# Two pre-norm decoder layers with routed feed-forwards on one core: planes cleared from SBUF, a shorter search round, later sums on GpSimd

## The chip, the cores and the metric

The kernel runs on one core of a Trainium2 chip. A core has TensorE (PE, matrix products; PEld is its weight load), VectorE (DVE), ScalarE (ACT), GpSimd (POOL) and SyncE (SP, which here only issues DMAs), 16 DMA engines that its queues share, an on-chip buffer SBUF and the matmul accumulator PSUM. Each engine takes its own instructions strictly in order and waits on semaphores. The metric is device microseconds of one execution; lower is better. Before the change three runs gave 1276.26, 1270.54 and 1273.44 us, median 1273.44 us.

## The reference

Four sequences of 512 tokens with 128 features pass two decoder layers. Each layer is self attention, cross attention to 77 context tokens, and a feed-forward with experts. Cut to what matters:

```python
def layernorm(x): return (x - mean(x)) / sqrt(var(x) + 1e-5)

def attn0(x):        # 16 heads of 8, rotary q and k, full (not causal) softmax
    q, k, v = x @ Wq.T, x @ Wk.T, x @ Wv.T
    q, k = rope(q, k)
    return (softmax(q @ k.T / sqrt(8)) @ v) @ Wo.T
def xattn0(ctx, x, mask): ...   # 16 heads, 77 keys, masked: -1e20 where mask == 0
def ffn0(x):         # "expert choice": the 4096 largest of 8 x 2048 scores, over all experts together
    scores = softmax(x @ gate.T).T               # 8 experts x 2048 tokens
    vals, idx = top_k(scores.reshape(-1), 4096)
    gate = zeros.at[idx // 2048, idx % 2048].add(vals)
    y = gelu(x @ W1[e] + b1[e]) @ W2[e] + b2[e]  # for every expert e
    return sum_e gate[e] * y[e] + gelu(x @ Ws1 + bs1) @ Ws2 + bs2
def attn1(x): ...    # 16 query heads, one shared key and value head of 8
def xattn1(x, ctx): ...                          # 8 heads of 64, with bias bo
def ffn1(x):         # top 2 of 8 experts for each token, weights renormalized, plus a shared MLP, plus x
    ...
x = x + attn0(layernorm(x)); x = x + xattn0(ctx, layernorm(x), mask); x = x + ffn0(layernorm(x))
x = x + attn1(layernorm(x)); x = x + xattn1(layernorm(x), ctx);       x = x + ffn1(layernorm(x))
```

## The kernel before, in words

The six blocks run one after another: SELF0, CROSS0, FFN0, SELF1, CROSS1, FFN1. `plan()` writes one list of steps, and each engine walks that list and emits its own part of each step, so a step's place in the list sets where it stands on every engine. Tokens are held as four batches of 512, `x` in SBUF as 128 partitions x 16 tiles x 128.

**Start.** SP loads x, constants, weights, writes the constant rows of the DRAM tensor `planes`, loads weight pack 1, and then (L864 to L866) clears three DRAM tensors `sums0..2` (2176 x 128 f32 each, 1088 KB): the source is one 512 byte row of zeros in DRAM, broadcast to 2176 rows. Behind these three DMAs on the same queue stand the stores that the first attention needs: the projection of q and k is split into a high and a low f16 half, stored to `planes` (L881), and loaded again in the layout of the heads as `qs` and `ks` (L901).

**Self attention** (`stream`, `self_attention`). The work is a stream of 16 units (batch b, head group g), each of 16 "max" matmuls (mx, whose row maxima DVE takes from PSUM, L1789) and 16 score matmuls with an exp on ACT (pt, L1190) and "pv" products (L1442). A lead of 22 maxes runs ahead of the first score; after 20 of them step mT turns the maxima around (L1398, L1400, and the copy to qm on ACT). After that each position of the stream holds one max and one score. Side work (normalizations, projections, outputs) is hung at positions of the stream by `chain`. In SELF0 the normalization of batches 1 to 3 is such side work. In SELF1 it is not: the steps `sum` and the normalization of batches 1 to 3 are merged into the lead (`later`), so that within the stream only the projections are left. Normalization of a batch is: `ln` on DVE (L1732, L1734, L1735), the power on POOL (rstd, L1028), `ln2` on DVE (xn, L1747), four transposes on PE, a copy on ACT and a subtraction on DVE (xl, L1754). POOL also turns the expert weights into f16 halves (`prepare`) at listed mT steps.

**FFN0.** Gate logits and softmax; then a search for the 4096th largest score, 15 rounds with two bits each (steps `bit`, `bsum`, `passed`): DVE makes three candidates (cand, L1869) out of the threshold thr, counts the scores above each (L1871), PE sums the counts over the partitions (L1647), DVE finds how many candidates pass (L1879), turns that into bits (L1882) and adds them to thr (L1883). `link` puts a wait behind an operation until it has ended. After each round one piece of the shared MLP is put in (an "up" or a "down" of its first matrices; a down is 12 matmuls, whose result DVE adds to x, L2114). Then come the lists of tokens for each of 39 tiles of 128 slots. For each tile POOL gathers the tokens (L1013), PE runs the expert, ACT scales by the gate (L1281), and POOL adds the rows into one of the three `sums` in DRAM (L1097, indirect DMA with an addition). Both are issued only after waits that their lists are known, `slots_known` and `targets_known`, counted in chunks of three tiles.

**After FFN0** SP loads the three sums of every batch (`back0`), and step `sum` adds them to x on DVE (L2081). CROSS1 and FFN1 follow; FFN1 is like FFN0, but stores rows without addition and needs no search.

## Time and profile before

| | |
|---|---|
| runs | 1276.26, 1270.54, 1273.44 us, median 1273.44 |
| the profiled execution | 1262.87 us, its span 1260.7 us |
| PE, DVE, ACT, POOL busy | 72%, 60%, 50%, 32% of the span |
| DMA | 105.23 MB, mean 83 GB/s |
| SELF0, first max to last mT | from 113.5 us |
| search of FFN0 | 504.7 to 553.6 us |
| routed tiles of FFN0 on POOL | to 700.1 us |
| first max of SELF1 | 727.3 us |
| end of the last addition | 1258 us |

The span begins with the first instruction and ends with the last. A timeline row gives start and length in us, then engine (SPq is the queue of SP: its length is the time that the issue took), line, operation, output<-input, a count where equal rows are merged, and in brackets how long the engine sat idle before it and what ended the wait. A window row gives for each engine its busy time, then the granted TensorE clock as a part of full speed (0.50 is 1.2 GHz, 1.00 is 2.4 GHz), the busy share of the DMA engines and the rate in GB/s.

### The profile page before, as it was taken

What the parts mean: (1) busy time and instruction counts of PE and PEld (TensorE: products, weight loads), DVE (VectorE), ACT (ScalarE), POOL (GpSimd) and SP (SyncE); (2) the same over time, 40 slices, a digit from 0 to 9 for tenths busy, and PEclk for the clock granted to TensorE, in tenths of its full rate; (3) what the DMA queues carried; (4) which work ended last, traced back from release to release, by engine and by line L of the source; (5) the groups of instructions that cost most, each with busy time, mean ns of one, the idle gap of its engine ahead of it and who ended that gap; (6) DMA issues with size and microseconds to landing.
All of it is one profiled execution on the core that took longest, in us unless ns stands there. A gap on an engine that the chain in (4) does not pass through costs nothing.

```text
span 1260.7 us, 23236 instructions
## 1 busy us (share of the span) xinstructions
PE 907.1 (72%) x7440; PEld 490.3 (39%) x7440; DVE 760.3 (60%) x1991; ACT 624.9 (50%) x1174; POOL 397.7 (32%) x442
## 2 busy tenths in 40 slices
PE   2003888898888897557878158989887889839973
PEld 0000222222224554346767012222222667628873
DVE  2003787978634455557763387877983665496544
ACT  1000576667576566103666117867776444425641
POOL 5000102504503333105888305321432000007773
PEclk7555798889799999557998558989998999868987
DMA  6764021212112220005988502311211000015886
GB/s 162 37 36 74 9 89 43 69 41 94 34 31 82 87 72 18 1 2 165 242 211 196 135 17 81 93 34 47 93 51 34 1 10 10 9 59 163 272 247 187
DMA packets 85944, 105.23 MB, mean 83 GB/s; under 512 B 12070, under 2 KB 58695, under 8 KB 85636
## 3 DMA queue, kind: packets, MB, share of 16 engines
q1 hardware_dynamic: 70388, 75.45, 23.0%
q0 software_dynamic: 15440, 28.29, 8.9%
q8 instruction: 65, 1.06, 0.4%
q14 instruction: 51, 0.42, 0.1%
HBM read 79.13 MB, written 28.44 MB: 85 GB/s over the span
## 4 chain that ended last, share of the span: by engine, by line
PE 40%; DVE 15%; issue 9%; DMA 5%; ACT 4%; POOL 4%; SPq 1%; POOLq 0%; DVEq 0%; ACTq 0%
PE pv L1442 6%; PE mx L1388 4%; DVE mneg L1789 3%; PE small L1418 2%; PE small L1316 2%; PE small L1318 2%; PE small L1317 2%; PE mx L1316 2%; PE mx L1318 1%; PE mx L1317 1%; DMA sums<-rope,target 1%; DVE xn L1747 1%; PE small L1477 1%; PE small L1629 1%; PE small L1449 1%
## 5 line engine op out<-in xcount | busy, mean ns | idle before, releaser
L1789 DVE TENSOR_REDUCE mneg<-mx 128x1 f16<-128x512 f32 x512 | 321.8, 686 | 164.3 <-PE mx L1388 162.0
L1190 ACT ACTIVATE pt<-small 128x512 f32<-128x512 f32 (+1 forms) x608 | 330.7, 598 | 177.4 <-PE small L1418 101.8
L1388 PE MATMUL mx<-ks,qs 32*128 32x512 f16 x512 | 137.6, 422 | 153.5 <-DMA qs<-planes 107.3
L1388 PEld LDWEIGHTS mx<-ks,qs 32*128 32x128 f16 x512 | 32.1, 92 | 333.7 <-issue 222.3
L1442 PE MATMUL pv<-pt,va 128*32 128x512 f32 x1024 | 151.4, 666 | 3.2 <-ACT pt L1190 3.0
L1028 POOL TENSOR_TENSOR rstd<-veps,minus_half 128x4 f32<-128x4 f32 x24 | 25.0, 1043 | 406.8 <-DVE veps L1735 406.8
L1418 PE MATMUL small<-qm,ks 32*128 32x512 f16 x512 | 127.2, 403 | 7.2 <-ACT pt L1190 7.1
L1013 POOL DMA_INDIRECT on<-tokens,source x78 | 79.4, 1018 | 94.3 <-issue 59.5
L1043 POOL TENSOR_TENSOR cl<-cf,ch 128x512 f16<-128x512 f32 (+1 forms) x21 | 23.9, 1136 | 172.3 <-ACT ch L1113 172.3
L1629 PE MATMUL small<-of_expert,b1r 128*128 128x128 f16 x312 | 72.4, 232 | 2.6 <-issue 1.3
L1113 ACT ACTIVATE qm<-small 128x512 f16<-128x512 f32 x32 | 19.7, 617 | 108.9 <-PE small L1400 108.9
L1266 ACT ACTIVATE va<-small 128x512 f32<-128x512 f32 x78 | 46.5, 596 | 53.6 <-PE small L1318 52.2
L1097 POOL DMA_INDIRECT sums<-rope,target x39 | 63.0, 1614 | 15.8 <-issue 10.0
L2067 DVE TENSOR_TENSOR va<-va 128x512 f16<-128x512 f32 x78 | 52.8, 686 | 8.7 <-ACT va L1113 8.7
L1784 DVE TENSOR_REDUCE mnegb<-mx 128x4 bf16<-128x308 f32 x64 | 29.7, 480 | 43.8 <-PE mx L1382 43.8
L1113 ACT ACTIVATE ch<-small 128x256 f16<-128x256 f32 (+1 forms) x40 | 14.9, 373 | 79.7 <-PE small L1614 79.5
L1318 PE MATMUL small<-ch,ks 128*128 128x128 f16 x208 | 48.8, 235 | 0.0
L1316 PE MATMUL small<-ch,ks 128*128 128x128 f16 x208 | 48.8, 235 | 0.0
L1317 PE MATMUL small<-cl,ks 128*128 128x128 f16 x208 | 48.8, 235 | 0.0
L1113 ACT ACTIVATE va<-va 128x512 f16<-128x512 f32 x78 | 48.3, 622 | 0.0
L1100 POOL DMA_INDIRECT routed<-rope,target x39 | 41.0, 1050 | 14.6 <-issue 8.5
L1418 PEld LDWEIGHTS small<-qm,ks 32*128 32x128 f16 x512 | 33.5, 94 | 30.4 <-issue 19.9
(354 smaller groups left out, 2286.4 us busy)
## 6 DMA issues: line engine op xcount, KB each, us to landing
ks<-halves SPq DMA_DIRECT2D x52, 256.0 KB
qs<-halves SPq DMA_DIRECT2D x52, 256.0 KB
w1f<-halves SPq DMA_DIRECT2D x26, 256.0 KB
w2f<-halves SPq DMA_DIRECT2D x26, 256.0 KB, 3.5
qs<-planes SPq DMA_DIRECT2D x48, 128.0 KB, 2.2
planes<-ch SPq DMA_DIRECT2D x40, 128.0 KB, 2.3
w1f<-in_w POOLq DMA_DIRECT2D x18, 256.0 KB, 3.0
w2f<-in_w POOLq DMA_DIRECT2D x18, 256.0 KB, 3.1
```

The source lines that it names most:

```text
L1013: eng.indirect_dma_start(gathered[:, to, 0:n], None, rows[:, :], bass.IndirectOffsetOnAxis(ap=source[:, i:i + 1], axis=0))\
L1097: eng.indirect_dma_start(sums[i % NSUM][:, :], at_row, ry[:, k % NY, :], None, compute_op=ALU.add)\
L1113: return eng.activation(out, in_, ACT.Copy)
L1190: eng.activation(pt[0:rows, t % NPT, :], small[0:rows, score_bank[u], :], ACT.Exp, scale=scale)\
L1316: mm(out, lh, rh, start=start, stop=False)
L1317: mm(out, lh, rl, start=False, stop=False)
L1318: return mm(out, ll, rh, start=False, stop=stop)
L1388: mm(mx[:, u % NMX, :], qs[r, slot_of[ph, n], tile(qt)], ks[r, ks_slot[ph, n], :], start=True, stop=True)\
L1418: mm(small[:, score_bank[u], :], ks[r, ks_slot[ph, n], tile(kt)], qm[r, n % 2, :], start=True, stop=True)\
L1442: last = mm(out, vals, pt[:, t, :], start=kt == 0, stop=kt == QT - 1)
L1629: mm(out, b1r[:, tile(ft)], of_expert[:, i:i + 1].to_broadcast([P, P]), start=True, stop=False)
L1789: eng.tensor_reduce(mneg[:, n % 2, qt, r:r + 1], mx[:, u % NMX, :], AX.X, ALU.max, negate=True)\
```

## The change

Four edits.

1. **Clearing.** The three DMAs from the zero row go. POOL sets 128 x 2048 words of `on` to zero behind its other first memsets. SP writes each `sums` tensor from there with two DMAs: 128 runs of 8 KB, and 128 rows of 512 bytes. They stand behind steps mT 8, 10 and 13 of SELF0.
2. **Search.** The candidates of the next round are made directly out of the bits and the old threshold, so the update of thr no longer stands between them. The piece of shared MLP stands between `bit` and `bsum` instead of behind `passed`.
3. **Sums.** The sums of batches 1 to 3 and their normalizations leave the lead of SELF1 and are hung in its stream, as in SELF0 (the sum one position after the start of the batch's chain, ln six later). The addition is done by POOL, each of its three operations after the one before.
4. **Waits.** POOL waits for `slots_known` and `targets_known` once per chunk, and for `helper_filled` only at each second gather.

```diff
@@ self_attention
-            return (list(zip((1, 4, 5), norm(ph, b))) if ph == SELF0 else []) + [(3, x) for x in self_project(ph, b)]
+            first = [] if ph == SELF0 else [(1, (("sum", b), 0))]
+            return first + list(zip((1 if ph == SELF0 else 6, 4, 5), norm(ph, b))) + [(3, x) for x in self_project(ph, b)]
@@ ffn
                 put("bit", k)
-                put("bsum", k, h=1)
-                put("passed", k)
                 for x in shared[:1]:
                     put(*x)
                 shared = shared[1:]
+                put("bsum", k, h=1)
+                put("passed", k)
@@ plan
-    later = [x for b in range(1, B) for x in [(("sum", b), 0)] + norm(SELF1, b)]
-    run(merge(self_head(SELF1) + self1_lead, later, 2))
+    run(self_head(SELF1) + self1_lead)
@@ sync
+        zeros = on_words[:, 4 * S:4 * S + NT * D]
-            for k in range(NSUM):
-                zero_row = a["zq"][0, 0:2 * D].bitcast(F32).partition_broadcast(NT * P + P)
-                sp.dma_start(sums[k], zero_row).then_inc(sem("sums_cleared"), 16)
+            CLEAR_AT = {("mT", SELF0, 8): 0, ("mT", SELF0, 10): 1, ("mT", SELF0, 13): 2}
+            def clear(k):
+                sp.wait_ge(sem("zeros_set"), 1)
+                sp.dma_start(sums[k][0:NT * P].rearrange("(p r) d -> p (r d)", p=P), zeros).then_inc(sem("sums_cleared"), 16)
+                sp.dma_start(sums[k][NT * P:NT * P + P], zeros[:, 0:D]).then_inc(sem("sums_cleared"), 16)
+                if key in CLEAR_AT:
+                    clear(CLEAR_AT[key])
@@ gpsimd
-                pool.wait_ge(sem("slots_known"), i // CHUNK + 1 if ph == FFN0 else CHUNKS + 1)
+                if i % CHUNK == 0 if ph == FFN0 else i == 0:
+                    pool.wait_ge(sem("slots_known"), i // CHUNK + 1 if ph == FFN0 else CHUNKS + 1)
+                        eng.memset(zeros, 0.0).then_inc(sem("zeros_set"), 1)
+                if kind == "sum" and args[0]:
+                    b, = args
+                    xb = x[:, b * QT:(b + 1) * QT, :]
+                    pool.wait_ge(sem("mx_read"), dve_emptied(at["rdown", FFN0, TILES - 1]["mx"]))
+                    pool.wait_ge(sem("biased"), B)
+                    for k in range(NSUM):
+                        pool.wait_ge(sem(f"back0_loaded{b}{k}"), 16)
+                        eng.tensor_tensor(xb, xb, back0[b][:, k], ALU.add).then_inc(sem(f"sums_added{b}"), 1)
+                        pool.wait_ge(sem(f"sums_added{b}"), k + 1)
-                    pool.wait_ge(sem("targets_known"), i // CHUNK + 1 if ph == FFN0 else CHUNKS + 1)
+                    if i % CHUNK == 0 if ph == FFN0 else i == 0:
+                        pool.wait_ge(sem("targets_known"), i // CHUNK + 1 if ph == FFN0 else CHUNKS + 1)
-                        if i + AHEAD >= NG:
+                        if i + AHEAD >= NG and (i + AHEAD - NG) % 2 == 0:
@@ vector
-                    link(eng.tensor_tensor(cand[:], cst(f"or{k}").bitcast(I32), thr[:].to_broadcast([P, 3]), ALU.bitwise_or))
+                    if k == BITS[0]:
+                        link(eng.tensor_copy(cand[:], cst(f"or{k}").bitcast(I32)))
-                    link(eng.tensor_tensor(thr[:], thr[:], inc[:], ALU.bitwise_or))
+                    if k:
+                        link(eng.scalar_tensor_tensor(cand[:], cst(f"or{k - 2}").bitcast(I32), inc[:], thr[:].to_broadcast([P, 3]),
+                                                      ALU.bitwise_or, ALU.bitwise_or))
+                    link(eng.tensor_tensor(thr[:], thr[:], inc[:], ALU.bitwise_or), k == 0)
...
```

The queue of SP at the start, before: `sums<-in_zq` are the three clears, `planes<-ch` and `planes<-cl` the stores of the first projections, `ks` and `qs` the loads that the first max waits for.

```order
L841 DMA wf<-in_pack 128x700
L866 DMA sums<-in_zq 2176x128 x3
L881 DMA planes<-ch 16x8x512 x2
L881 DMA planes<-cl 16x8x512
L881 DMA planes<-ch 16x8x512
```

The same queue in the changed kernel, at the start and then, behind the line of dots, at the second clear, between the last store of the batch 3 projections and the next loads of head groups:

```order
L842 DMA wf<-in_pack 128x700
L886 DMA planes<-ch 16x8x512 x2
L886 DMA planes<-cl 16x8x512
...
L886 DMA planes<-ch 16x8x512
L869 DMA sums<-on 128x2048
L870 DMA sums<-on 128x128
```

Nothing now stands between the weight pack and the first stores; each clear is a pair of DMAs in the middle of SELF0.

DVE in the search, one round with a down, before: cand, three counts, passed, inc, thr, and then the addition of the down.

```order
L1869 TENSOR_TENSOR cand<-const,thr 128x3
L1871 TENSOR_SCALAR t,part<-pr,cand 128x128 x3
L1879 TENSOR_SCALAR passed,left<-small 128x3
L1882 TENSOR_SCALAR inc<-left 128x1
L1883 TENSOR_TENSOR thr<-thr,inc 128x1
L2114 TENSOR_TENSOR x<-mx,x 128x128
```

The same in the changed kernel:

```order
L1891 TENSOR_SCALAR t,part<-pr,cand 128x128 x3
L2137 TENSOR_TENSOR x<-mx,x 128x128
L1899 TENSOR_SCALAR passed,left<-small 128x3
L1902 TENSOR_SCALAR inc<-left 128x1
L1904 SCALAR_TENSOR_TENSOR cand<-const,inc,thr 128x3
L1906 TENSOR_TENSOR thr<-thr,inc 128x1
```

The addition of the down moved from behind thr to between the counts and passed, where DVE waits for PE; cand moved ahead of thr.

DVE at the head of SELF1, before, from the sum of batch 0 on (`x<-x,cross`, `x<-x,on` are the additions of a sum, `mneg` the row maxima):

```order
L2081 TENSOR_TENSOR x<-x,cross 128x512 x3
L1732 BN_STATS stats<-x 128x6 x4
L1734 BN_AGGR mv<-stats 128x2 x4
L1735 TENSOR_SCALAR veps<-mv 128x4
L1747 TENSOR_SCALAR xn<-x,mv,rstd 128x128 x4
L1789 TENSOR_REDUCE mneg<-mx 128x1 x2
L1754 TENSOR_TENSOR xl<-small,xh 128x512
L1789 TENSOR_REDUCE mneg<-mx 128x1 x2
L2081 TENSOR_TENSOR x<-x,on 128x512 x3
L1789 TENSOR_REDUCE mneg<-mx 128x1 x2
```

and in the changed kernel:

```order
L2103 TENSOR_TENSOR x<-x,cross 128x512 x3
L1751 BN_STATS stats<-x 128x6 x4
L1753 BN_AGGR mv<-stats 128x2 x4
L1754 TENSOR_SCALAR veps<-mv 128x4
L1766 TENSOR_SCALAR xn<-x,mv,rstd 128x128 x4
L1773 TENSOR_TENSOR xl<-small,xh 128x512
L1808 TENSOR_REDUCE mneg<-mx 128x1 x30
L1751 BN_STATS stats<-x 128x6 x4
```

Thirty maxima now stand in a row; the additions of the later batches are gone from DVE and the normalization of batch 1 comes behind them.

## Rows read from the trace of the kernel before

**Rows 1.** Windows: from:to length, busy time of engines, PEclk, DMA share, GB/s.

```profile
17.00:113.50 96.50, 0.00 (x0) 0.00 (x0) 0.35 (x1) 1.11 (x2) 6.67 (x11) 0.51 0.63 46
...
520.00:560.00 40.00, 22.09 (x143) 17.92 (x143) 20.50 (x130) 1.86 (x4) 3.42 (x3) 0.50 0.01 1
...
600.00:650.00 50.00, 40.37 (x616) 36.62 (x615) 38.45 (x150) 32.63 (x74) 40.55 (x32) 1.00 0.91 236
```

**Rows 2.** Timeline of the start, all engines: start us, us, instruction, idle before.

```profile
13.85 41.59 SPq L866 DMA_DIRECT2D sums<-in_zq  x3
...
18.09 1.15 POOL L1043 TENSOR_TENSOR cl<-cf,ch 128x512 f16<-128x512 f32 x1 [1.56 <-ACT ch L1113]
...
55.49 37.03 SPq L881 DMA_DIRECT2D planes<-ch  x2
...
113.51 0.80 PE L1388 MATMUL mx<-ks,qs 32*128 32x512 f16 x3 [97.08 <-DMA qs<-planes]
```

**Rows 3.** DMA issues of the first 110 us: KB each, median us to landing.

```profile
sums<-in_zq SPq DMA_DIRECT2D x3, 1088.0 KB, 64.2
```

**Rows 4.** Timeline of the head of SELF1: last half, first max.

```profile
720.16 1.15 POOL L1043 TENSOR_TENSOR cl<-cf,ch 128x512 f16<-128x512 f32 x1 [1.43 <-ACT ch L1113]
...
727.33 0.68 PE L1388 MATMUL mx<-ks,qs 32*128 32x512 f16 x2 [9.63 <-DMA qs<-planes]
```

**Rows 5.** Timeline of ACT: copies qm of units 0 and 12, SELF0, then SELF1.

```profile
126.14 0.60 ACT L1113 ACTIVATE qm<-small 128x512 f16<-128x512 f32 x1 [107.64 <-PE small L1400]
...
308.94 0.63 ACT L1113 ACTIVATE qm<-small 128x512 f16<-128x512 f32 x1
...
752.41 0.60 ACT L1113 ACTIVATE qm<-small 128x512 f16<-128x512 f32 x1 [0.91 <-PE small L1400]
...
914.90 0.63 ACT L1113 ACTIVATE qm<-small 128x512 f16<-128x512 f32 x1
```

**Rows 6.** Timeline of the search, DVE and PE: first rounds, last round.

```profile
504.68 0.16 DVE L1869 TENSOR_TENSOR cand<-const,thr 128x3 int32<-128x3 int32 x1
...
505.81 0.59 PE L1647 MATMUL small<-part,ones 128*128 128x3 f32 x2 [3.63 <-DVE t L1871]
...
508.17 0.59 PE L1647 MATMUL small<-part,ones 128*128 128x3 f32 x2 [0.46 <-DVE t L1871]
...
550.24 0.15 DVE L1869 TENSOR_TENSOR cand<-const,thr 128x3 int32<-128x3 int32 x1
...
552.94 0.31 PE L1318 MATMUL mx<-w2h,cross 128*128 128x128 f16 x1
...
553.57 0.28 DVE L1887 TENSOR_SCALAR t<-pr,thr 128x128 f32<-128x128 f32 x1
```

**Rows 7.** Timeline of PE: the first turn of the maxima, in SELF0 and SELF1.

```profile
125.07 0.61 PE L1398 MATMUL small<-qs,const 128*128 128x512 f16 x1
...
751.34 0.61 PE L1398 MATMUL small<-qs,const 128*128 128x512 f16 x1
```

**Rows 8.** Timeline of DVE in SELF0: normalization of batch 1, one rotary operation.

```profile
129.07 0.86 DVE L1732 BATCH_NORM_STATS2 stats<-x 128x6 f32<-128x128 f32 x4
...
132.86 1.11 DVE L1747 TENSOR_SCALAR xn<-x,mv,rstd 128x128 f32<-128x128 f32 x4
...
141.13 0.69 DVE L1754 TENSOR_TENSOR xl<-small,xh 128x512 f16<-128x512 f32 x1 [1.41 <-ACT xh L1113]
...
157.71 0.69 DVE L1777 TENSOR_TENSOR cf<-rope 128x512 f32<-128x512 f32 x1
```

**Rows 9.** Timeline of DVE and POOL, a normalization beside POOL's subtractions.

```profile
495.82 3.66 DVE L1747 TENSOR_SCALAR xn<-x,mv,rstd 128x128 f32<-128x128 f32 x4 [0.70 <-POOL rstd L1028]
...
496.87 2.26 POOL L792 TENSOR_TENSOR on<-pt,on 128x512 f16<-128x512 f32 x2
```

**Rows 10.** Timeline of POOL: a gather of the first twelve, a later gather.

```profile
577.56 0.94 POOL L1013 DMA_INDIRECT on<-tokens,source  x1 [0.30 <-issue]
...
640.41 0.99 POOL L1013 DMA_INDIRECT on<-tokens,source  x1 [0.30 <-PE small L1593]
```

16 lines of the change are left out of this document (8 added, 8 removed).

## The prediction, written before the changed kernel ran

> **What bounds the kernel now.** I read the 40 slices of the page first, then windows over every stretch where PE was low, then the timeline of those stretches, and the chain of waits for the order of stages. No engine bounds the whole. Three stretches stand out. From 17 to 113.5 us no engine works: PE 0.00, POOL 6.67 us of 96.50, while the DMA engines are 63% busy at a mere 46 GB/s [rows 1]. The timeline says why: the last half of k is ready at 18.09 + 1.15 = 19.24 us, but SP is stuck issuing the three clears for 41.59 us, its next two stores take another 37.03 us to issue, and the first max starts at 113.51 us, after PE idled 97.08 us for a DMA [rows 2]. One clear takes 64.2 us to land [rows 3]. The second is the search, where PE has 22.09 busy us in 40 and the clock is at its lower level, 0.50 or 1.2 GHz [rows 1]. The third is the lead of SELF1, in which DVE does normalizations while PE waits.
>
> **Edit 1, the start.** With the clears gone, what is late next is the path that was always there: last half of k, stores, loads, first max. The trace holds that path without clears, at the head of SELF1: the half ends at 720.16 + 1.15 = 721.31 and the first max starts at 727.33, 6.02 us later [rows 4]. So the first max comes at 19.24 + 6.02 = 25.3 us, and the gain is 113.51 - 25.3 = 88.2 us. Everything behind it shifts by that, since in those 96.5 us nobody worked ahead. The zeros' memset on POOL is hidden: POOL has 90 us of nothing there now, and about 15 us of nothing after the shift.
>
> The cost comes in the new place. Each clear moves 1.09 MB. At the 236 GB/s that the routed tiles reach [rows 1] that is 4.6 us; at 46 GB/s, the rate of the old ones, 24 us. What queues behind it is the load of head groups two units ahead, so it has two units of cover. A unit takes (914.90 - 752.41)/12 = 13.5 us in SELF1 and 15.2 us in SELF0 [rows 5], so the cover is 30 us less a few for stores and loads. POOL's weight loads also pass the same engines; POOL has idle time there. I take 0 for the price; its ends are 0 and, at 46 GB/s with everything behind late by what a 24 us clear leaves uncovered plus the weight loads, about 10 us for each of three, 30 us.
>
> The old clears were 512 byte packets. The Trainium skill ("DMA: Bandwidth & Descriptors", section "Why small descriptors are slow (HBM only)") gives a packet a fixed overhead of about 3 cycles beside its beats, which for 512 bytes is an estimate of under 20%. By that rule packet size is not what made 46 GB/s, and 8 KB runs alone would not mend it; what is left is the one row that all packets read, or something on the write side. The trace cannot tell the two apart, and this is why the slow clear is a rival below.
>
> **Edit 2, the search.** 15 rounds take 553.57 - 504.68 = 48.9 us [rows 6]. A round with a down takes 553.57 - 550.24 = 3.33 us, because DVE adds the down's result before the next candidates, and the down starts on PE only behind the sum of counts; its last matmul ends at 552.94 + 0.31 = 553.25. A round with an up, where DVE does not wait for PE, takes 508.17 - 505.81 = 2.36 us [rows 6]. After the change the down runs while DVE counts, and the addition fills the time in which DVE waits for PE's sum, which is 0.59 us and more. The down needs about 1.4 us on PE (0.45 us behind the sum's start until 553.25) and a round has over 2, so PE does not become the bound. So every round is the 2.36 us one, less one linked operation of 0.16 us with its gap, plus an unlinked one: about 2.25 us. The last up also waits for its gelu, some 0.5 us once. 15 x 2.25 + 0.7 = 34.5 us; the gain is 14.4 us. The search is on the path: lists, gathers and tiles come behind it. Ends: 0 if the chain finds another wait, and 18 us if PE, busier, is granted 2.4 GHz and the sum shortens by 0.2 us a round.
>
> **Edit 3, the lead of SELF1.** From first max to the first turn of the maxima SELF1 takes 751.34 - 727.33 = 24.0 us, SELF0, whose lead holds maxes alone, 125.07 - 113.51 = 11.6 us [rows 2, 4, 7]. The changed lead is SELF0's: gain 12.4 us. The normalizations now cost inside the stream. What that is worth I read from the two streams over the same twelve units: SELF0 308.94 - 126.14 = 182.8 us with the normalizations inside, SELF1 914.90 - 752.41 = 162.5 us without [rows 5]. The 20.3 us between them pay for three normalizations and three times the rotary work. DVE's part of a normalization is 0.86 + 1.11 + 0.69 = 2.66 us, of the rotary work six operations of 0.69 = 4.1 us [rows 8]. Shared by that, normalizations cost 20.3 x 2.66/6.8 = 8 us. Ends 0 and 20.3. Net gain 4.4 us.
>
> POOL does the nine additions, about 1.15 us each as its other two-input operations of this size [rows 4]; batch 1's come right behind the last half of k, long before ln asks for them. Batch 2's stand behind two weight preparations and should be ready a few us before ln; batch 3's have time. The first weight preparation, 13 us, now stands ahead of batch 1's halves, so those come later, but they are asked for only after two more units. I take 0 for all of it.
>
> One row warns about POOL beside DVE: the four xn take 3.66 us with POOL's two subtractions of 2.26 us beside them, against 1.11 us alone [rows 8, 9]. If each of the nine additions held DVE up for its length it would be 9 x 1.15 = 10.4 us. But where they now stand DVE mostly reads maxima out of PSUM. The Trainium skill ("SBUF — State Buffer", section "SBUF: two separate sides") states the rule: a DVE operation that has two SBUF inputs or runs in a two-port mode and a GpSimd operation lock one another out for a whole instruction. The xn row agrees, 3.66 against 1.11 us. By that rule a normalization that meets an addition is late and one that meets none is not.
>
> **Edit 4, fewer waits.** A gather with one wait takes 0.94 us after a gap of 0.30, one with two waits 0.99 after the same 0.30 [rows 10]. So a wait that is met costs 0.05 us at most and the gap is not its doing. POOL is what paces the tiles of FFN0, 40.55 us of 50 [rows 1], so what it saves counts: 27 tiles at up to 0.1 us is 2.7 us; I take 0.5. If the gap of 0.30 went wherever no wait is left (some 17 gathers), it would be 5.
>
> **Sum.** 88.2 + 14.4 + 4.4 + 0.5 = 107.5 us. The profiled execution took 1262.87 us (span 1260.7), so its like comes to 1155.4 us. It lay 10.6 us under the median of the runs, 1273.44. Whether that difference remains depends on where it arose: if in the slow clears it is gone. I keep half of it: 1155.4 + 5.3 = 1160.7, rounded to 1161 us.
>
> **Rivals.**
> A. *The clears stay slow.* For: the packet rule above, and 46 GB/s with no named cause. Against: stores of halves and out go fast elsewhere. Time: 1161 + 10 to 30, say 1181.
> B. *Moved work costs its full price.* SELF1's stream comes out like SELF0's whole difference, 20.3 instead of 8, or POOL's additions lock DVE, 10.4. For: rows 9. Against: PSUM reads. Time 1161 + 12 = 1173.
> C. *The search speeds up the clock.* PE busy all the round is granted 2.4 GHz, and the sum, and perhaps the list steps behind it, shorten: 1161 - 5 = 1156.
> D. *Slower.* Place: SP's queue in SELF0. If each clear again takes 64.2 us to land [rows 3] and holds every load behind it, it exceeds the cover of 25 us by 39; stores and loads of each of three are late, and then the preparations for FFN0: from (107.5/3) + 25 = 61 us per clear on, the change loses. At 64.2 it is 1161 + 3 x 39 = 1278.
> E. *The change does not free the start.* If the stores to planes are slow by themselves, the first max comes at perhaps 60 us: 1161 + 35 = 1196. Against: the same stores in SELF1 need 6 us to first max [rows 4].
>
> **Chances.** Forecast (with its scatter) 65%, B 14%, C 10%, A 7%, E 2%, D 1%, others 1%. The time is that of the forecast, 1161 us. The range has to hold the offset of the runs (0 to 10.6), B and C whole, and the lower half of A: 1146 to 1182 us. What a measurement can tell from no change is about 0.5%, 6 us. All but D and what I cannot name are faster by more than that: faster 0.98, same 0.01, slower 0.01.
>
> **What would show it.** First max near 25 us with no `sums` ahead of it; each `sums<-on` landing in about 5 to 8 us; search from first candidates to choose near 34.5 us with rounds of 2.25; SELF1 from first max to first turn near 12 us and twelve units of about 170 us; POOL's gaps still 0.30. I am wrong if the first max is later than 35 us, if PE waits in SELF0 for qs or ks, if DVE waits for PE in the search for more than the sum of counts, or if ln of SELF1 waits for POOL.

## The result, and the profile after

Four executions of the changed kernel took 1175.16, 1177.58, 1184.66 and 1172.84 us, median 1176.4. The kernel before stands at 1274.85 us beside it, the median of four. The ratio is 0.9228, with the interval 0.9157 to 0.9299: 98 us faster. Run again in the experiments, the ratio was 0.9192 (0.9129 to 0.9255). Forecast were 1161 us and a range of 1146 to 1182: the time lies in the range, 15 us above the forecast. Medians here are of all executions of a kernel, ratios compare only its fast ones, those within 1.5% of its fastest.

The profiled execution of after took 1175.16 us, span 1173.0; of before it was 1262.87, span 1260.7. These two differ by 87.7 us, less than the medians do, and one question below is why.

The head of the page of the changed kernel:

```profile
PE 926.5 (79%) x7440; PEld 490.6 (42%) x7440; DVE 755.8 (64%) x1982; ACT 625.9 (53%) x1174; POOL 414.2 (35%) x452
```

PE was busy 907.1 us before and is 926.5 now, for the same number of matmuls, DVE 760.3 before. Work was not added to PE; as the windows below show, more of it ran at the lower clock.

**The start.** Timeline of the changed kernel, the queue of SP and the engines, until the first max:

```profile
16.13 1.22 SPq L886 DMA_DIRECT2D planes<-ch  x2
...
17.67 1.15 POOL L1051 TENSOR_TENSOR cl<-cf,ch 128x512 f16<-128x512 f32 x1 [1.57 <-ACT ch L1132]
...
24.92 0.80 PE L1407 MATMUL mx<-ks,qs 32*128 32x512 f16 x3 [8.91 <-DMA qs<-planes]
```

The stores, which stood 41.59 us behind the clears' issue and took 37.03 us themselves [rows 2], now take 1.22 us at once. The last half is ready at 18.82, the first max 6.10 us later; the first max moved from 113.51 to 24.92, 88.6 us. POOL's memset of the zeros (1.82 us) starts at 21.05, in time that POOL has. The clears in their new place, by the view of one line:

```profile
L869 SPq DMA_DIRECT2D sums<-on x3: 422/422/587, 136.8 to 213.3; - x3
...
DMA to landing us min/median/max: 4.2/4.4/5.3
```

Issued in 0.4 to 0.6 us, landed in 4.2 to 5.3, against 64.2 [rows 3].

**The search** runs from the first cand at 422.39 to the last scan at 459.68: 37.3 us, before 48.9 [rows 6].

**The head of SELF1**, DVE and ACT. Twenty maxima now stand in a row:

```profile
636.24 12.05 DVE L1808 TENSOR_REDUCE mneg<-mx 128x1 f16<-128x512 f32 x20 [13.67 <-PE mx L1407]
...
648.23 0.60 ACT L1132 ACTIVATE qm<-small 128x512 f16<-128x512 f32 x1 [20.08 <-PE small L1419]
```

The first max is at 635.60. From it to the first qm is 12.6 us; before it was 752.41 - 727.33 = 25.1 [rows 4, 5].

**The streams.** Windows of the changed kernel, from qm 0 to qm 12 and from there to qm 15, first of SELF0, then of SELF1. The columns are those of [rows 1]: PE, PEld, DVE, ACT, POOL, clock, DMA share, GB/s.

```profile
37.54:222.73 185.19, 162.03 (x974) 45.73 (x976) 152.54 (x306) 125.02 (x231) 48.10 (x60) 0.86 0.23 75
222.73:275.50 52.77, 44.96 (x255) 12.61 (x251) 34.89 (x66) 32.34 (x66) 16.56 (x28) 0.74 0.08 26
648.23:819.12 170.89, 154.28 (x956) 44.34 (x958) 140.01 (x287) 124.50 (x237) 62.12 (x81) 0.89 0.20 64
819.12:865.86 46.74, 41.21 (x235) 11.15 (x231) 32.77 (x66) 29.74 (x57) 19.92 (x29) 0.78 0.17 57
```

The same windows of the kernel before:

```profile
126.14:308.94 182.80, 159.81 (x974) 45.81 (x976) 152.34 (x306) 124.99 (x231) 48.11 (x60) 0.87 0.18 58
308.94:358.23 49.29, 41.01 (x255) 12.09 (x251) 34.69 (x66) 32.13 (x67) 16.55 (x28) 0.83 0.08 28
752.41:914.90 162.49, 144.86 (x944) 41.62 (x947) 132.44 (x246) 122.32 (x233) 53.45 (x74) 0.93 0.22 68
914.90:954.09 39.19, 34.16 (x235) 10.51 (x231) 32.50 (x66) 29.47 (x57) 15.80 (x24) 1.00 0.16 55
```

The reader is to compare the fourth rows. They hold nearly the same work, DVE 32.8 against 32.5 us, yet the one takes 46.74 us at 0.78, the other 39.19 at 1.00. Such differences add up to what the profiles hide: 2.4 + 3.5 us in SELF0, 7.5 in the end of SELF1, and part of the 8.4 in the twelve units of SELF1.

Where the 87.7 us between the profiles went: start -88.6, SELF0 +5.9, search -11.6, FFN0's scatters and what lies around them +2.7 (from the end of the search to SELF1's first max, profiles of kernels with the same lists and tiles take 173.8 to 177.5 us, so this is within what single executions scatter), lead of SELF1 -12.5, its twelve units +8.4, its last units +7.5, the rest +0.5.

### The profile page after: what moved, and what is told of

Same layout as the page of the kernel before. It is cut to its first block, busy times and chain, and to the rows that moved or that the text cites. A ratio compares the mean times of both kernels' runs of the same rounds, so it can differ in the third digit from the quotient of the medians.

```text
span 1173.0 us, 23152 instructions
## 1 busy us (share of the span) xinstructions
PE 926.5 (79%) x7440; PEld 490.6 (42%) x7440; DVE 755.8 (64%) x1982; ACT 625.9 (53%) x1174; POOL 414.2 (35%) x452
## 4 chain that ended last, share of the span: by engine, by line
PE 43%; DVE 16%; issue 9%; DMA 6%; POOL 5%; ACT 4%; SPq 1%; POOLq 0%; DVEq 0%; ACTq 0%
PE pv L1461 7%; PE mx L1407 5%; DVE mneg L1808 3%; PE small L1437 3%; PE small L1335 2%; PE small L1337 2%; PE small L1336 2%; DMA ks<-halves 1%; PE small L1648 1%; PE small L1496 1%; PE small L1468 1%; DVE stats L1751 1%; PE mx L1556 1%; PE mx L1335 1%; DVE xn L1766 1%
## 5 line engine op out<-in xcount | busy, mean ns | idle before, releaser
L1407 PE MATMUL mx<-ks,qs 32*128 32x512 f16 x512 | 143.9, 440 | 56.0 <-DVE mneg L1808 34.6
L1461 PE MATMUL pv<-pt,va 128*32 128x512 f32 x1024 | 159.7, 700 | 2.6 <-ACT pt L1209 2.3
L1036 POOL TENSOR_TENSOR rstd<-veps,minus_half 128x4 f32<-128x4 f32 x24 | 25.1, 1044 | 328.7 <-DVE veps L1754 328.7
L1437 PE MATMUL small<-qm,ks 32*128 32x512 f16 x512 | 132.3, 421 | 7.5 <-ACT pt L1209 7.5
L1285 ACT ACTIVATE va<-small 128x512 f32<-128x512 f32 x78 | 46.6, 597 | 55.1 <-PE small L1337 51.4
L2090 DVE TENSOR_TENSOR va<-va 128x512 f16<-128x512 f32 x78 | 52.8, 687 | 8.8 <-ACT va L1132 8.8
L1335 PE MATMUL small<-ch,ks 128*128 128x128 f16 x208 | 48.9, 235 | 0.0
L1336 PE MATMUL small<-cl,ks 128*128 128x128 f16 x208 | 48.9, 235 | 0.0
L1348 PE MATMUL small<-const,xn 128*128 128x128 f32 x96 | 19.6, 339 | 35.8 <-DVE xn L1766 34.8
L1119 POOL DMA_INDIRECT routed<-rope,target x39 | 41.8, 1073 | 14.4 <-issue 9.1
```

Source lines behind the costliest of these rows:

```text
L1335: mm(out, lh, rh, start=start, stop=False)
L1336: mm(out, lh, rl, start=False, stop=False)
L1407: mm(mx[:, u % NMX, :], qs[r, slot_of[ph, n], tile(qt)], ks[r, ks_slot[ph, n], :], start=True, stop=True)\
L1437: mm(small[:, score_bank[u], :], ks[r, ks_slot[ph, n], tile(kt)], qm[r, n % 2, :], start=True, stop=True)\
L1461: last = mm(out, vals, pt[:, t, :], start=kt == 0, stop=kt == QT - 1)
```

## The experiments

Four theories had to be told apart: why the old clears were slow (row, packet size, place), what each edit is worth by itself, what the search lost against the forecast, and whether the longer stream of SELF1 comes from the normalizations in it, from GpSimd, or from the clock.

A table of the stages in the profiles, in us, helps to read them all. S0 and S1 are SELF0 and SELF1; "12" is from qm 0 to qm 12, "last" from qm 12 to qm 15, with the granted clock behind; "lead" runs from the first max to the first qm.

| kernel | first max | S0 12 | S0 last | search | S1 lead | S1 12 | S1 last |
|---|---|---|---|---|---|---|---|
| before | 113.5 | 182.8 (.87) | 49.3 (.83) | 48.7 | 25.1 | 162.5 (.93) | 39.2 (1.00) |
| after | 24.9 | 185.2 (.86) | 52.8 (.74) | 37.1 | 12.6 | 170.9 (.89) | 46.7 (.78) |
| again | 25.0 | 190.6 (.81) | 51.5 (.77) | 37.1 | 12.6 | 169.1 (.91) | 46.8 (.78) |
| waits_undone | 25.1 | 182.8 (.87) | 49.3 (.83) | 37.1 | 12.6 | 168.9 (.90) | 43.3 (.88) |
| search_undone | 24.9 | 189.2 (.83) | 51.4 (.77) | 48.7 | 12.6 | 169.1 (.91) | 39.2 (1.00) |
| sums_undone | 25.8 | 185.6 (.87) | 49.4 (.83) | 37.1 | 25.1 | 159.8 (.94) | 39.2 (1.00) |
| start_only | 25.0 | 189.2 (.83) | 52.8 (.74) | 48.7 | 25.1 | 172.7 (.84) | 43.3 (.88) |
| search_one_input | 25.0 | 183.6 (.87) | 52.8 (.74) | 37.5 | 12.6 | 171.3 (.88) | 43.2 (.88) |
| sums_on_dve | 25.0 | 185.2 (.86) | 49.2 (.83) | 37.1 | 12.6 | 178.4 (.86) | 46.7 (.78) |
| norms_earlier | 25.1 | 183.3 (.87) | 49.3 (.83) | 37.1 | 12.6 | 182.5 (.81) | 39.2 (1.00) |
| clear_at_start | 30.0 | 179.7 (.91) | 49.5 (.83) | 37.1 | 12.6 | 171.0 (.88) | 41.8 (.92) |
| clear_kinds | 25.3 | 213.7 (.76) | 53.8 (.75) | 37.1 | 12.6 | 172.2 (.86) | 43.4 (.84) |
| clear_many_rows | 25.0 | 189.3 (.83) | 52.8 (.74) | 37.1 | 12.6 | 174.2 (.86) | 41.8 (.92) |
| keep_warm | 25.0 | 189.4 (.83) | 47.9 (.86) | 37.1 | 12.6 | 169.2 (.91) | 41.8 (.92) |

(Each kernel is told under its name below. The search column is measured from the first count, 0.2 us behind the first cand.)

### The changed kernel once more (again)

No edit. 

> The changed kernel itself once more, as the measure for the three beside it. Ratio to the kernel before 0.923, within 0.005. If the clock phases of the attentions fall at the same places again (lower level at about 705 to 720 and 840 to 860 us of the profile), they belong to the program; if they move, they are chance of the execution.

Six executions, median 1176.6 us, ratio 0.9192 (0.9129 to 0.9255). The last units of SELF1 took 46.8 us at 0.78 again, but the other low stretches moved: SELF0's twelve units took 190.6 us at 0.81, after 185.2 at 0.86. So the clock differs from one execution to the next. Of the two readings of the expectation neither holds whole: the low stretch at the end came back, the others moved.

How much that is worth can be read from all executions, since each comes with its mean granted clock. Over 96 executions of the 13 kernels of this case, each compared with its own kernel's mean, the time goes with the clock at 9.5 us for 0.01 (correlation -0.94), and what is left is a scatter of 3 us. The clocks of the changed kernel (ten executions) lay between 0.837 and 0.863, those of before between 0.787 and 0.841. The mean clock of a kernel holds its idle time too, so kernels with different waits are not compared by it, but those that differ little are. That scales the times to a clock of 0.85: after 1174.2 +- 1.9.

### Edit 3 taken back (sums_undone)

```diff
-            first = [] if ph == SELF0 else [(1, (("sum", b), 0))]
-            return first + list(zip((1 if ph == SELF0 else 6, 4, 5), norm(ph, b))) + ...
+            return (list(zip((1, 4, 5), norm(ph, b))) if ph == SELF0 else []) + ...
-    run(self_head(SELF1) + self1_lead)
+    later = [x for b in range(1, B) for x in [(("sum", b), 0)] + norm(SELF1, b)]
+    run(merge(self_head(SELF1) + self1_lead, later, 2))
```

> The changed kernel with edit 3 taken back (sums of batches 1 to 3 on VectorE and their normalizations in the lead of SELF1, as before). Theory of the prediction (lead 12.4 us dearer, stream 8 us cheaper): 4 us slower than the changed kernel. Theory from the profile of the changed kernel (the stream lost 16 us for the 12 of the lead): 4 us faster, with the lead from first max to first qm again 25 us and the stream from the first to the last qm at 202 us. If the 7.5 us lost in the last four units are chance of the clock and not of the edit, it is 4 us slower after all and its stream too shows a longer low stretch in some executions.

Median 1175.9 us, ratio 0.9245 (0.9191 to 0.9300): by the times alone neither better nor worse than the changed kernel. The lead is 25.1 again. The stream, SELF1 12 and last:

```profile
657.22:816.98 159.76, 142.19 (x944) 41.29 (x947) 132.35 (x246) 122.23 (x234) 53.30 (x74) 0.94 0.22 69
816.98:856.17 39.19, 34.17 (x235) 10.54 (x231) 32.51 (x66) 29.46 (x57) 15.90 (x24) 1.00 0.16 55
```

The stream is 18.7 us shorter than in the first profile of after, as the second theory expected. But DVE has only 7.6 us less to do, and the clock is higher. To part the two, take the price of the lower level from the last units: 46.74 us at 0.78 hold 2 x 0.22 x 46.74 = 20.6 us at 1.2 GHz, and 7.55 us more than at 1.00, so 0.37 us for each us at the lower level. With this taken off, the twelve units come to 156 to 158 us in the five kernels with edit 3's stream (after, again, waits_undone, search_undone, search_one_input), to 154 to 158 in the five later ones that keep its additions on GpSimd, and to 152 to 154 in before, sums_undone and start_only: edit 3 costs 4 us in the stream at equal clock and brings 12.5 in the lead. At a mean clock of 0.85 sums_undone stands at 1178.8 +- 2.5 us, 4.6 slower than after. That is too little by an estimated 3.5 us, since its longer lead adds 12.5 us at 0.50 and so lowers its mean clock by 12.5 x 0.35/1175 = 0.0037 without any work having run slower. So edit 3 is worth some 5 to 8 us at equal clock; the plain medians, 1175.9 and 1176.6, do not show it. Whether it brings more low stretches by itself is open: nine of the eleven profiles with it show 41.8 to 46.8 us in the last units, but search_undone and norms_earlier have 39.2 with it, and start_only has 43.3 and a stream of 172.7 us without it.

### Edit 4 taken back (waits_undone)

```diff
-                if i % CHUNK == 0 if ph == FFN0 else i == 0:
+                if True:
                     pool.wait_ge(sem("slots_known"), ...)
```

and the same for `targets_known` and `helper_filled`. 

> The changed kernel with edit 4 taken back (all waits for lists and filled helpers are there again). Theory: a met wait costs nothing behind the fixed 0.30 us gap of an indirect DMA, so no difference (within 1 us of the changed kernel) and first to last scatter stays at 113 us. Rival: the saved waits were worth 2 to 5 us, then it is that much slower and the gaps of GpSimd in the tiles grow.

Median 1170.9 us, ratio 0.9196 (0.9142 to 0.9250), at 0.85 1172.8 +- 2.5. No difference that can be measured; first to last scatter 110.6 us. In the changed kernel POOL has the gap of 0.30 us also before gathers with no wait at all:

```profile
478.26 0.97 POOL L1021 DMA_INDIRECT on<-tokens,source  x1 [0.30 <-issue]
479.54 0.97 POOL L1021 DMA_INDIRECT on<-tokens,source  x1 [0.30 <-issue]
```

This profile gave more than it was made for. Its SELF0 has the clears inside and takes 182.80 us and 49.29 us at 0.87 and 0.83:

```profile
37.71:220.51 182.80, 159.81 (x974) 45.92 (x976) 152.35 (x306) 124.95 (x231) 48.08 (x60) 0.87 0.23 76
220.51:269.80 49.29, 41.02 (x255) 12.12 (x251) 34.69 (x66) 32.12 (x66) 16.54 (x28) 0.83 0.09 28
```

Before, without the clears, it was 182.80 and 49.29 at the same clock. So the clears cost nothing in their new place, to a hundredth of a us, and the 5.9 us that SELF0 lost in the first profile were the clock.

### Edit 2 taken back (search_undone)

```diff
                 put("bit", k)
+                put("bsum", k, h=1)
+                put("passed", k)
                 for x in shared[:1]:
                     put(*x)
                 shared = shared[1:]
-                put("bsum", k, h=1)
-                put("passed", k)
```

with the old cand and thr. 

> The changed kernel with edit 2 taken back. The profile of the changed kernel has 37.3 us from the first candidates to the last threshold, before it was 48.9: so 11 to 12 us slower than the changed kernel, and the search again 48 to 49 us. If it is 14 us or more, something outside the search also gained from edit 2; if under 9, a part of the gain is given back in the tiles behind it.

Median 1182.9 us, ratio 0.9282 (0.9232 to 0.9331). That is 0.009 or 11.5 us above the changed kernel beside it by the ratios, 6.3 by the medians, 8.4 at a clock of 0.85, where its 11.6 us more of search at 0.50 hide an estimated 3. The stages say it more sharply: the search takes 48.7 us again, not 37.1, and from its end to SELF1's first max it is 175.3 us against 175.9 and 173.9 in the two profiles of the changed kernel. So the 11.6 us show fully, and no part is seen to be given back behind the search.

### Edit 1 alone (start_only)

The kernel before with `zeros`, `clear(k)` and CLEAR_AT in place of the three DMAs from the zero row. 

> The kernel before with edit 1 alone (zeros in SBUF, clears in the middle of SELF0). Theory: 88 us faster than before (ratio 0.931), the first max at 25 us, SELF0 no longer than before at equal clock, everything behind as before. If the clears cost in their new place, SELF0 is longer than 182.8 + 49.3 us at a granted clock of 0.87 and 0.83, and the gain is under 85. Rival: the edits help one another and edit 1 alone gives under 80 us.

Ratio 0.9274 (0.9203 to 0.9345), median 1188.5 us against 1285.1 of before beside it: 93 to 97 us, with the first max at 24.95. That is a little more than the 88.6 us of the stages; the interval holds them. At a clock of 0.85 it is 1186.2 +- 3.0, 12 us above after. It has 24 us more at 0.50 in search and lead, which lower its mean clock by 0.007, an estimated 7 us; 12 + 7 = 19 us then stand against 11.6 for edit 2 and 12.5 - 4 = 8.5 for edit 3, so the edits add up within what the runs can tell. The profiled execution had SELF1's twelve units at 172.7 us and 0.84 without any normalization in them, which is why the length of one stream in one profile says little on edit 3.

### Candidates from one tensor (search_one_input)

```diff
-                        link(eng.scalar_tensor_tensor(cand[:], ..., inc[:], thr[:].to_broadcast([P, 3]), ...
-                    link(eng.tensor_tensor(thr[:], thr[:], inc[:], ALU.bitwise_or), k == 0)
+                        link(eng.tensor_scalar(cand[:], ..., inc[:], thr[:], ALU.bitwise_or, ALU.bitwise_or))
+                    link(eng.tensor_scalar(thr[:], thr[:], inc[:], None, ALU.bitwise_or), k == 0)
```

> The changed kernel with the new candidates and the new threshold made by operations that read one tensor and take the rest as scalars of a partition, in place of those with two tensor inputs. Theory (the three slow candidates, 0.52, 1.08 and 0.94 us against 0.22, waited until GpSimd's subtraction ended, since both want the port that two-input operations need): no candidate is over 0.3 us, and the search takes 34.4 to 34.8 us in place of 37.1. Rival (DVE is held up by something else in those rounds, such as the write of GpSimd or the PSUM read of PE): the three slow ones stay, 37.1 us. The whole kernel 2.5 us faster, under what its runs can tell.

What it was to explain stands in these rows of the changed kernel, POOL and DVE in the search:

```profile
428.48 1.16 POOL L793 TENSOR_TENSOR on<-pt,on 128x512 f16<-128x512 f32 x1 [11.94 <-DVE on L2121]
...
428.94 0.15 DVE L1902 TENSOR_SCALAR inc<-left 128x1 int32<-128x1 f32 x1
...
429.13 0.52 DVE L1904 SCALAR_TENSOR_TENSOR cand<-const,inc,thr 128x3 int32<-128x3 int32 x1
...
433.90 1.16 POOL L793 TENSOR_TENSOR cross<-pt,cross 128x512 f16<-128x512 f32 x1 [4.27 <-ACT cross L1132]
...
434.00 1.08 DVE L1904 SCALAR_TENSOR_TENSOR cand<-const,inc,thr 128x3 int32<-128x3 int32 x1
...
439.33 2.27 POOL L793 TENSOR_TENSOR cross<-pt,cross 128x512 f16<-128x512 f32 x2 [4.27 <-ACT cross L1132]
...
439.56 0.94 DVE L1904 SCALAR_TENSOR_TENSOR cand<-const,inc,thr 128x3 int32<-128x3 int32 x1
...
440.54 1.07 DVE L1906 TENSOR_TENSOR thr<-thr,inc 128x1 int32<-128x1 int32 x1
```

A cand takes 0.22 us. These end at 429.65, 435.08 and 440.50, and POOL's subtractions at 429.64, 435.06 and (the first of two) 440.5; thr ends with the second, 441.61 against 441.60. Together 0.30 + 0.86 + 0.72 + 0.91 = 2.8 us. The inc at 428.94, with POOL in the middle of its operation, is not held. In the kernel before, three counts of 0.34 to 0.35 us ran from 513.25 on inside a subtraction of POOL from 513.22 to 514.37, and none was held.

In the experiment the search took 37.5 us, against 37.1 by the same measure. The theory fell in its form: candidates that read one tensor are held just the same, but the threshold no longer is:

```profile
441.68 2.26 POOL L793 TENSOR_TENSOR cross<-pt,cross 128x512 f16<-128x512 f32 x2 [4.33 <-ACT cross L1132]
...
441.91 0.94 DVE L1904 TENSOR_SCALAR cand<-const,inc,thr 128x3 int32<-128x3 int32 x1
...
442.89 0.21 DVE L1906 TENSOR_SCALAR thr<-thr,inc 128x1 int32<-128x1 int32 x1
```

So the second tensor input is not all that asks for the port. The Trainium skill ("SBUF — State Buffer", section "SBUF: two separate sides") names two kinds of VectorE operation that lock against GpSimd, those with two SBUF inputs and those in a two-port mode. The rows of the changed kernel agree with the first kind: its cand and thr, each with two SBUF tensors as inputs, are held to the end of the subtraction. Whether the cand of the experiment is of the second kind no run shows, nor why thr of one element is not held in the new form. What the freed thr saved went into the form itself: cand 0.29 in place of 0.22, fourteen times, and thr 0.21 in place of 0.16, fifteen times. The whole kernel: median 1173.0 us, ratio 0.9164 (0.9105 to 0.9223), at 0.85 1175.4, as the changed kernel.

### Sums on VectorE inside the stream (sums_on_dve)

```diff
-                if kind == "sum" and args[0]:
-                    ...
-                elif key == ("sum", 0):
+                elif kind == "sum":
```

> The changed kernel with the sums of batches 1 to 3 on VectorE, at the same places in the stream. Theory (GpSimd's additions cost the stream nothing, the normalizations do): VectorE does 9 additions of 0.70 us more, so the stream of SELF1 is 0 to 6 us longer than the 169 to 171 us of the changed kernel, and never shorter. Rival (GpSimd's additions lock VectorE out for about 10 us): the stream is 4 us or more shorter.

Ratio 0.9323 (0.9248 to 0.9397), median 1190.6 us; twelve units 178.4 us at 0.86, DVE busy 146.5 in place of 140.0. With the clock taken off the stream is 160 us, 3 more than with GpSimd, and the kernel stands at 1178.3 +- 3.0 at 0.85, 4 us slower. The rest of its distance is its lower clock. The first theory holds, and GpSimd's additions did not lock VectorE to any amount that shows: with them VectorE is busy 140.0 us over the twelve units of after, without them and without the normalizations 132.4 in before, and the 7.6 us between are no more than three normalizations of 2.66 us [rows 8] ask for.

### Normalizations at another place (norms_earlier)

```diff
-            ready[b] = chain(max((b - 1) * G * U - U // 2, 0), prep(b))
+            ready[b] = chain(max((b - 1) * G * U - U // 2 - (14 if prep(b)[0][1][0][0] == "sum" else 0), 0), prep(b))
-                          ("mT", SELF1, 1): (9,), ("mT", SELF1, 2): (10, 11), ("mT", SELF1, 6): (12,),
+                          ("mT", SELF1, 1): (9,), ("mT", SELF1, 2): (10,), ("mT", SELF1, 4): (11,), ("mT", SELF1, 6): (12,),
```

> The changed kernel with the chain of sum, normalization and projection of batches 2 and 3 of SELF1 started 14 positions earlier, so that it no longer meets the normalization of CROSS1 in the same unit, and the weight preparation 11 moved from mT 2 to mT 4, so that the addition of batch 2 does not stand behind it. Theory (two normalizations at one place make VectorE late, PE thin, and then the clock falls): fewer low stretches, the twelve units 164 to 167 us in place of 169 to 171, and the last four 39 to 43 in place of 43 to 47; 4 to 8 us faster. Rival (the low stretches do not come from that meeting): as long as the changed kernel within 2 us at equal clock. It is slower if the earlier projections find their buffers still in use.

The theory fell. Twelve units took 182.5 us, with the clock at 0.81, and only the last units were shorter, 39.2 us at 1.00:

```profile
644.46:826.99 182.53, 164.50 (x956) 44.67 (x958) 140.45 (x287) 125.35 (x237) 67.75 (x88) 0.81 0.20 62
```

DVE's work is unchanged (140.5 us), and with 0.37 us for each us at the lower level it is 157 us, as after. Median 1187.9 us, ratio 0.9202 (0.9094 to 0.9309), 1175.2 at 0.85. The two normalizations meeting at one place are not what lowers the clock.

### Three kinds of clear (clear_kinds)

```diff
             def clear(k):
                 sp.wait_ge(sem("zeros_set"), 1)
+                if k == 0:
+                    zero_row = a["zq"][0, 0:2 * D].bitcast(F32).partition_broadcast(NT * P + P)
+                    sp.dma_start(sums[k], zero_row)...
+                if k == 1:
+                    rows = sums[k][0:NT * P].rearrange("(t p) d -> p t d", p=P)
+                    sp.dma_start(rows, zeros.rearrange("p (t d) -> p t d", t=NT))...
```

> The changed kernel with three kinds of clear, each in its place in SELF0: sums0 (behind mT 8) from the one row of zeros in DRAM, as before; sums1 (behind mT 10) from SBUF, but in pieces of 512 bytes; sums2 (behind mT 13) from SBUF in runs of 8 KB. Theory (what was slow is the one DRAM row that all packets read): sums0 lands late, in 24 to 64 us, and holds up loads of qs and ks behind it; sums1 and sums2 land in 4 to 8 us. Rival (the packet size does it): sums1 is as slow as sums0. Rival (only the company of the first stores and loads at the start does it): all three land in under 10 us. If sums0 takes 64 us here too, SELF0 is 20 to 40 us longer, which is the price that the slower rival of the prediction had for one clear.

By line: the one from the row in DRAM

```profile
L871 SPq DMA_DIRECT2D sums<-in_zq x1: 539/539/539, 139.7 to 139.7; - x1
...
DMA to landing us min/median/max: 33.4/33.4/33.4
```

the one from SBUF in 512 byte pieces

```profile
L875 SPq DMA_DIRECT2D sums<-on x1: 591/591/591, 220.6 to 220.6; - x1
...
DMA to landing us min/median/max: 5.6/5.6/5.6
```

and the one in 8 KB runs landed in 4.2. So packet size is worth at most 1.4 us (the three clears of after, all in 8 KB runs, lie 1.1 apart), the source 28. One old clear takes 33.4 us alone; three of them make 100, about the stretch that stood idle at the start.

Its price in the stream: twelve units 213.7 us at 0.76, against 185.2 in after, some 28 us (the kernel, of two executions, has a median of 1203.9 and a ratio of 0.9429, 0.9332 to 0.9527). The loads of qs and ks behind the clear are not what costs: TensorE waits for none of them. The waits between 130 and 260 us, in us in total, times, longest, name another path:

```profile
POOL w1h L1015 <- DMA w2f<-in_w: 38.6, 4, 28.9
DVE xn L1775 <- POOL rstd L1045: 16.0, 1, 16.0
PE mx L1416 <- DVE mneg L1817: 23.8, 13, 16.2
```

A load of expert weights on POOL's queue takes 29.4 us to land beside the slow clear, where 3.2 is usual. POOL, which walks its list in order, waits 28.9 us for it, and the power rstd of a normalization stands behind that work. So DVE waits 16.0 us for rstd, its maxima stop, and PE idles for 16.2 us. The other 12 us go with the clock: beside that stop the twelve units hold 35 us more at the lower level than in after, at 0.37 each.

### Many rows in DRAM (clear_many_rows)

```diff
+                if k == 0:
+                    many_rows = a["zq"][:, 0:2 * D].bitcast(F32).unsqueeze(1).to_broadcast([P, NT + 1, D])
+                    sp.dma_start(sums[k].rearrange("(p r) d -> p r d", p=P), many_rows)...
```

> The changed kernel, but sums0 (behind mT 8) is cleared from DRAM once more, now from 128 different rows of zeros, 1 KB apart, each read 17 times, in place of the one row read 2176 times (that took 33.4 us). Theory (the slow thing is one row, read by all engines): it lands in 4 to 10 us and SELF0 is as long as in the changed kernel. Rival (any clear from DRAM to DRAM in pieces of 512 bytes is slow, whatever rows it reads): it takes 25 to 35 us again and SELF0 is over 205 us for its first twelve units, as with one row (213.7).

```profile
L871 SPq DMA_DIRECT2D sums<-in_zq x1: 618/618/618, 144.5 to 144.5; - x1
...
DMA to landing us min/median/max: 9.2/9.2/9.2
```

9.2 us in place of 33.4, with as many packets of the same size: it was the one row. The two DMAs also differ in shape (2176 rows, or 128 x 17), so one may ask whether the old one simply ran on few DMA engines. The rate says no. One such clear alone moved 36 GB/s with the DMA engines 16% busy (clear_kinds, 145 to 150 us), three together moved 36 GB/s with them 66% busy (before, 30 to 55 us): more busy engines brought no more bytes. SELF0's twelve units took 189.3 us at 0.83, as other kernels have at that clock. Two executions gave a median of 1181.0 us, ratio 0.9216 (0.9148 to 0.9284).

### Clears from SBUF at the old place (clear_at_start)

```diff
+            for k in range(NSUM):
+                clear(k)
-                if key in CLEAR_AT:
-                    clear(CLEAR_AT[key])
```

and the memset of the zeros ahead of POOL's other work. 

> The changed kernel with its clears, from SBUF, back at the start of the queue, ahead of the first stores, the zeros being set on GpSimd before anything else. Theory (the source was slow, not the place): three clears of 1.09 MB at some 200 GB/s and their issues delay the first max by 12 to 18 us (to 37 to 43 us), so it is 12 to 18 us slower than the changed kernel. Rival (the place is what matters): the first max comes later than 60 us. If the first max comes under 30 us, the place was worth nothing.

First max at 30.04 us, 5.1 later than after, and no more: both numbers of the theory were too high, since a clear landed in 7.2 us and they overlapped. Two executions of 1167.0 and 1183.4 us, ratio 0.9204. So of the 88.6 us the source brought 83.5 and the place 5.1.

### TensorE kept busy in the waits (keep_warm)

```diff
+                    if (n, qt, j) == (0, 0, 0) and ph in (SELF0, SELF1):
+                        mx_free(u)
+                        for _ in range(20):
+                            mm(mx[:, u % NMX, :], w(WQ[ph]), xh[:, 0], start=True, stop=True)
```

and 40 of them ahead of the first transpose of SELF1. 

> The changed kernel with matrix products added that nobody reads, in places where TensorE waits: 20 ahead of the first max of SELF0 and of SELF1 each, and 40 in the wait for the sums of batch 0 in front of SELF1. Theory (the clock is granted by what TensorE did just before, so the low stretch at the head of both attentions, 31 and 29 us behind the first max, is the echo of the wait): the clock is at 2.4 GHz at the first qm or soon after, and each of the two streams is 5 to 7 us shorter: 10 to 14 us faster in all, and that is a version which beats both kernels. Rival (the level has another cause, or the products come too late): the low stretches stay where they are, and the kernel is 0 to 5 us slower, by what the added products delay the first max.

The first max came at 25.02 as before, and the clock was at the upper level up to it. It did not stay:

```profile
15.00:25.00 10.00, 5.35 (x33) 2.56 (x32) 1.60 (x3) 1.17 (x3) 8.25 (x11) 1.00 0.46 141
25.00:40.00 15.00, 13.94 (x33) 3.09 (x33) 13.90 (x24) 1.19 (x2) 1.33 (x3) 0.50 0.15 46
40.00:65.00 25.00, 23.04 (x90) 5.01 (x89) 16.91 (x39) 13.39 (x24) 2.96 (x5) 0.50 0.00 1
```

In the changed kernel the same windows have 0.63, 0.50 and 0.63. But TensorE was not kept busy up to the first max. The products ended at 20.51 us, and then it waited for the loads, in SELF0 and in SELF1 alike:

```profile
25.02 0.80 PE L1416 MATMUL mx<-ks,qs 32*128 32x512 f16 x3 [4.51 <-DMA qs<-planes]
637.69 0.80 PE L1416 MATMUL mx<-ks,qs 32*128 32x512 f16 x3 [4.84 <-DMA qs<-planes]
```

In SELF1 the clock was down to 0.53 in the window from 636 to 637 us, ahead of the first max. So the fall follows an idle stretch, and the maxima are not shown to cause it; the experiment moved the fall but did not do what it was made for. What the runs do show is how long the low level lasted: from 25 to 66 us it stayed at 0.50, with PE shown busy 93% of the time. The Trainium skill ("TensorE: Matmul & The Clock Gate", section "Part 1: The HAM clock gate (the "warmup" mystery)") says that a busy TensorE is given 2.4 GHz and an idle one 1.2. The fall agrees with that, the 41 us at 0.50 behind it do not, by the busy share that the profile shows. Ratio 0.9235 (0.9167 to 0.9304), median 1176.3: nothing is gained. Whether products that reach up to the first max would hold the level is not tested.

No version measured here is faster than the changed kernel by more than its runs can tell.

## Why the prediction was right, and where not

**Start: right.** First max 24.92 (forecast 25.3), gain 88.6 (88.2). The path without the clears was read from SELF1's head, 6.02 us from last half to first max [rows 4], and came to 6.10. The clears' price of 0 held exactly (waits_undone). The prediction left open whether the row or the write side was slow: it was the row, and packet size was not it, as it said, though 5.6 against 4.2 us is more than its estimate of under 20%. Rivals A, D and E fell. D had a slow clear hold the loads of the stream for 39 us; the one in clear_kinds cost some 28, and by POOL's weight load and the rstd behind it, a path that the prediction had set aside with "POOL has idle time there".

**Search: the mechanism right, the gain too large.** Rounds are 2.29 us (2.25), 15 of them 34.4. The term missed 2.8 us: four times VectorE waits out a subtraction of GpSimd. The warning stood in [rows 9] and was weighed for edit 3 alone, not for the new cand. It cost more than before because of where the operations now fall. POOL's subtractions used to meet mostly counts, and two thr were held, 0.41 and 0.25 us in place of 0.16; now cand and thr stand where they start. The clock stayed at 0.50, so rival C fell:

```profile
420.00:460.00 40.00, 28.22 (x174) 20.61 (x172) 30.93 (x187) 5.90 (x9) 4.58 (x4) 0.50 0.00 1
```

**Edit 3: the lead right (12.5 for 12.4), the stream's price twice too high at equal clock.** The 8 us came from a comparison of SELF0 with SELF1 [rows 5], and those rows stood at 0.87 and 0.93: some of their 20.3 us were clock. At equal clock normalizations in the stream cost some 4 us. The first profile showed 8.4, which looked like a hit and was half clock. Rival B gave 1173 us, nearer to the measured 1176 than the forecast, but by a mechanism that the runs exclude: neither the stream's 20 us nor a lock by the additions.

**Edit 4: no gain**, forecast 0.5. The gap of 0.30 us is the DMA's own.

**The offset: this is the step that failed.** The profiled execution of before was 10.6 us under its median, and the prediction kept half of it, supposing that the slow clears might have made the difference. They did not. Before ranged over 24 us in eleven executions (1262.96 to 1287.24), after over 21 in six beside them (1161.47 to 1182.27): the scatter stayed whole, and it goes with the clock. With the whole offset the forecast would have been 1155.4 + 10.6 = 1166. The other 10 us: between the two profiles 87.7 us went, 19.8 less than the forecast's sum. Those are the search's 2.8, edit 4's 0.5, 2.7 around the scatters of FFN0, and low stretches of the clock, 5.9 in SELF0 and 7.5 in the last units of SELF1, with 0.4 left over. 10.6 of them are the luck of the profile of before, and 1.2 is what the profile of after lay under its own median: 19.8 - 10.6 + 1.2 = 10.4 = 1176.4 - 1166. At equal clock the terms together come out nearer than that: edit 3 brought 4 us more than forecast, which covers most of what search, edit 4 and FFN0 lost. So some 8 of the 10 us are the clock, for which the sum had no term but the halved offset, and the wide range held them. Whether the changed kernel is granted less clock in SELF1 because of edit 3 stays open.

Fastest against fastest, measured beside each other, it is 1262.96 - 1161.47 = 101.5 us, by medians 98.5 and 102.1, against the forecast sum of 107.5.

## What to carry to other kernels

A DMA that reads one short row again and again is slow because of that row, whatever else looks guilty; zeros belong in SBUF. Before two stages are compared, or a profile is set against a median, look at the granted clock of both. What starts or ends a low stretch inside the streams these runs do not show: moved normalizations and added products did not prevent it. Here 0.01 in the mean clock was 9.5 us, about what edit 2 or edit 3 brought. And a small VectorE operation on a serial path should be checked against what GpSimd does at that moment, not only against its own length. GpSimd in turn holds others up when it waits for its own DMA ahead of a small operation that they need, as rstd in clear_kinds.

## What the hardware showed that was not expected

- One 512 byte row in DRAM as the source of 1088 KB: 33.4 us. 128 rows: 9.2 us. SBUF in 512 byte pieces (1024 KB): 5.6 us, in 8 KB runs: 4.2 us. From the one row the rate was 36 GB/s with the DMA engines 16% busy and with them 66% busy.
- A VectorE operation on 3 elements a partition took 1.08 in place of 0.22 us, because it waited until GpSimd's subtraction ended; the form with one tensor input was held as well.
- TensorE's clock fell from 2.4 to 1.2 GHz behind 4.5 us in which TensorE did nothing, and stayed there for 41 us, though matmuls were shown for 93% of them (keep_warm, SELF0).
- The same instructions, with the same DVE work, took 39.19, 41.8, 43.3 or 46.7 us in the last units of SELF1, at 1.00, 0.92, 0.88 and 0.78 of the clock.
